# Last attention layer of four: attention probabilities from a second score product instead of from PE transposes

## Chip, cores, metric

One core of one Trainium2 chip. The metric is the device time of the whole kernel in microseconds (us), as the median of several runs. All data are float32.

## What is computed

64 sequences of 128 positions and 160 channels go through four cross-attention layers. In each layer every batch entry b has 77 context tokens of 256 channels, 20 heads of 8 channels, and

```python
q, k, v = x @ Wq, ctx @ Wk, ctx @ Wv          # per head: 128 x 8, n x 8, n x 8
out = softmax(q @ k.T / sqrt(8)) @ v
x = x + out @ Wout + bout
```

Layers 0 to 2 attend over all 77 tokens. Layer 3 (the last) treats the last 4 tokens as image tokens: its text attention runs over the first 73 tokens alone, and a second branch attends over the 4 image tokens with logits that are the sum of the ordinary scores and of a term made from the normalised text output; its result is scaled by a mask per position and added to the text output before the output projection.

## The kernel before

**Units and steps.** The work is cut into units c; unit c is layer c % 4 of batch entry c // 4 - c % 4, so that four consecutive units are layers 0, 1, 2, 3 of four different entries. There are 256 units, c = 0 to 267 with gaps at both ends. Every engine has its own program, a loop over steps t; in step t unit t gets its first scores, unit t - 1 its probabilities, unit t - 2 its product with the values, and unit t - 3 (for the last layer t - 7) its output projection. `raised(...)` gives the semaphore count that says "event done for unit c". Steps are named here by t % 4: in steps 3 the last layer's unit gets its first scores, in steps 0 its probabilities.

**Probabilities, layers 0 to 2.** (1) PE `scores` (L770) writes queries x tokens into PSUM `ps_s`, heads in four quadrants of 32 rows, banks z = 3, 0, 1, 2. (2) DVE `top_of` (L1177, four reductions) takes each head's maximum into a column of `top`. (3) PE `turn_top` (L834) transposes `top`; it waits for all four reductions of its step. (4) The transposed maxima are added to the queries in spare rows of each quadrant: either DVE `add_top` (L1168), or, where `moved(c)` holds (c from 16 to 247), ACT `tops` (L1050) copies them to `top_t` and SP `move_top` (L594) sends them with four DMAs into `q_sb`. The keys hold -1 in these rows (`minus`, added at L1000). (5) PE `exponents` (L804) multiplies again, keys on the partitions this time, in 14 blocks of 32 contracted rows (two records each); the maxima come off in the product. (6) ACT `exps` (L1065) takes the exponential into `p_t`.

**Probabilities, last layer.** `topped` is false for it, so (3) to (5) do not happen. DVE `less_top` (L1192) subtracts the maxima into `probs`, ACT `text_exps` (L1073) takes the exponential in place, PE `turn` (L820) turns `probs` in 14 full transposes, and ACT `exps` only copies (L1063). `probs` is also read by DVE `weigh` (L1217) three steps on. GpSimd `clear` and `mark` (L1390, L1396) write 0 and then 1 in its image columns, once per last-layer unit.

**Order on PE in a step** (`step`, L925 to L974): scores, the turning of older outputs (L904), queries of the next unit (L749), keys (L672, in steps 3 and 0), `product` (L848), `project_out` (L915), values, `gram_wave` (L868/L873, in steps 1 and 2), `turn_top` (L834), then `second` (L804, or L820 in steps 0), `turn_back` (L881), and the rest. `project_rest` (L920, four records, releases `y_psum`) stands in the gaps near the end of `exponents`; where unit t - 1 is a last-layer one, it stands ahead of `turn_top`:

```python
if out(t):
    project_out(k, t)
    if not topped(t - 1):
        project_rest(k, t, 0)
        project_rest(k, t, 1)
```

**Order on DVE in steps 0 and 1.** Step 0: `top_of`, five small steps of the image branch (L1273 to L1285), `new_x` (L1328, L1330; waits for `y_psum`), four more small steps, `results` (L1230, L1238; waits for `turn_back`), seven small steps (L1283 to L1301). Step 1: `top_of` again first.

**SP queue.** In order: `place_values` (L577, v_rows, in steps 0), context, `place_gram`, `share_values`, `move_top`, `next_x` (L531, in steps 0), `store` (L537, in steps 3).

**Start.** ACT issues the loads of keys and queries, then 16 small mask loads (`ld_mask`). DVE needs the masks (L1149) before `minus`, and only then puts the query weights in order (L516); PE's queries wait for that. In step -1 the values of entry 0 follow the queries on PE.

Of the kernel before, what the change touches and what calls it, by code (L numbers as in the profile page):

```python
# [26 lines left out]

BH = 6
GH = 3
GT = GH * T  # L30
GD = GH * D
QUAD = 32
# [33 lines left out]
MOVED = (16, 248)  # L66
# [68 lines left out]
def topped(c):  # L135
    return exists(c) and layer(c) != L - 1
# [101 lines left out]
def build(nc, a):  # L238

    ctx = ExitStack()  # L240
    with ctx:
# [25 lines left out]
        minus = sb("minus", [128, 1])  # L267
        wq_lead_in = sb("wq_lead_in", [128, L * 2 * QROWS])
# [104 lines left out]
        def chunk(kind, g):  # L373
# [6 lines left out]
        ld_v = sem("ld_v")  # L380
        ld_k = sem("ld_k")
# [40 lines left out]
        p_clear = sem("p_clear")  # L422
# [17 lines left out]
        p_marked = sem("p_marked")  # L440
# [61 lines left out]
        VALUES_IN = [(ident[:, :], a["ident"]), (wv[:, :], a["wv"])] + by_row(wo_lead, wo_tail, a["wo"])  # L502
# [4 lines left out]
        N_SET, N_SET_POOL = 18, 5  # L507
        N_LD, N_LD_V, N_LD_Q, N_LD_MASK = 16 * len(REST_IN), 16 * len(VALUES_IN), 16 * len(QUERIES_IN), 16 * 4 * 4
# [11 lines left out]
        def _(sp):  # L520
# [112 lines left out]
        def _(pe):  # L633
# [174 lines left out]

            def turn(k, c):

                pe.wait_ge(p_clear, raised(k, ip, c))
                if not exists(c + 1):
                    pe.wait_ge(s_sub, raised(k, ip, c, per=4))
                for i, z in enumerate(BANKS):
                    pe.wait_ge(x_exp, raised(k, ip, c - 1, per=4, more=i + 1))
                    for j in range(groups_in(z)):
                        for kind in range(2):
                            n, at, _ = chunk(kind, 2 * z + j)
                            to = z * 512 + (2 * j + kind) * S
                            ins = pe.transpose(ps_s[0:n, to:to + S], probs[:, at:at + n], ident[:, :])  # L820
                    ins.then_inc(e_psum, 1)

            def second(k, c):
                if ip(c):
                    turn(k, c)
                else:
                    exponents(k, c)
# [97 lines left out]
            def step(k, t):  # L925
                if k is None and t == -1:
                    pe.wait_ge(w_order, 2 * len(RUNS))
                    pe.wait_ge(ld_v, N_LD_V)
                    pe.wait_ge(setup, N_SET + 2)
                    pe.wait_ge(setup_pool, N_SET_POOL)  # L930
# [24 lines left out]
                if e_values(t):  # L955
                    values(k, t)
# [6 lines left out]
                if exists(t - 1):  # L963
                    second(k, t - 1)
# [8 lines left out]
                if e_values(t):  # L973
                    values_rest(k, t)  # L974
# [5 lines left out]
        def _(act):  # L980
            for tile, src in KEYS_IN:
                act.dma_start(tile, src).then_inc(ld_k, 16)
            for tile, src in QUERIES_IN:
                act.dma_start(tile, src).then_inc(ld_q, 16)
            act.wait_ge(set_mask, 2)
# [7 lines left out]
            act.wait_ge(setup, N_SET + 2)  # L993
# [10 lines left out]
            def image_tokens(k, t):  # L1004
# [39 lines left out]
            def tops(k, c):  # L1044

                act.wait_ge(top_psum, raised(k, topped, c))
                i = (c - 1 if moved(c - 1) else c - 2) % 3
                if moved(c - 1) or moved(c - 2):
                    act.wait_ge(top_ready[i], raised(k, MOVED_IN[i], c - 1, per=64, first=0))
                act.activation(top_t[:, :], ps_q[:, 2 * S:3 * S], ACT.Copy).then_inc(top_evac, 1)  # L1050

            def exps(k, c, i):
# [9 lines left out]
                if ip(c):  # L1062
                    act.activation(to, source, ACT.Copy).then_inc(p_ready, 1)  # L1063
                else:
                    act.activation(to, source, ACT.Exp, scale=SCALE).then_inc(p_ready, 1)  # L1065
# [29 lines left out]
            def step(k, t):  # L1095
                if ip(out_step(t)):
                    image_turned(k, t)
# [15 lines left out]
                if e_values(t):  # L1113
                    values(k, t)
# [9 lines left out]
                if e_values(t):  # L1124
                    values_rest(k, t)
# [6 lines left out]
        def _(dve):  # L1132
            for tile in (mask_k, pick):
                dve.memset(tile[:, :], 0.0).then_inc(set_mask, 1)
# [6 lines left out]
            dve.memset(ones[:, :], 1.0).then_inc(setup, 1)  # L1141
            for i in range(GH):
# [4 lines left out]
            assert len(zeros) + 2 + GH == N_SET  # L1147
# [3 lines left out]
            dve.tensor_scalar(minus[:, :], picked[:, :], -1.0, None, ALU.mult).then_inc(setup, 1)  # L1151
            dve.wait_ge(ld_q, N_LD_Q)
# [55 lines left out]
            def weigh(k, t, i):  # L1208
# [165 lines left out]
        def _(pool):  # L1374
            for tile in (wk, wkip, probs, no_ip, ip_six):
                pool.memset(tile[:, :], 0.0).then_inc(setup_pool, 1)
# [5 lines left out]

            def text_only(ap):
                return ap.rearrange("p (h t) -> p h t", t=T)[:, :, TXT:T]

            def clear(k, c):

                pool.wait_ge(w_ready, raised(k, ip, c - 1, per=4))
                z = no_ip[:, :].rearrange("p (h t) -> p h t", t=NIP)
                pool.tensor_tensor(text_only(probs[:, 0:H * T]), z, z, ALU.mult).then_inc(p_clear, 1)  # L1390

            def mark(k, c):

                pool.wait_ge(e_psum, raised(k, exists, c, per=4))
                one = ones[:, 0:H * NIP].rearrange("p (h t) -> p h t", t=NIP)
                pool.tensor_tensor(text_only(probs[:, 0:H * T]), one, one, ALU.mult).then_inc(p_marked, 1)  # L1396
# [159 lines left out]
```

## Time and profile before

| what | value |
|---|---|
| runs | 2092.51, 2096.82, 2095.51 us; median 2095.51 |
| profiled execution, device time | 2092.44 us |
| its span, first to last instruction | 2090.6 us |
| mean granted PE clock | 0.983 of full speed |
| PE busy (matmul) | 2017.5 us, 97% |
| DVE busy | 1482.3 us, 71% |
| ACT busy | 1109.5 us, 53% |
| GpSimd (POOL) busy | 460.5 us, 22% |

The profile is of one execution. An engine's rows give start, duration, line and tiles; a bracket behind a row says how long the engine sat idle before it and what ended the wait. PE's matmuls overlap, so the distance between starts, not the duration, is what a group costs.

### The profile page before, as it was taken

The numbers are of one execution on the slowest core, as the hardware profiler recorded it, in microseconds if no ns is written. First come the engines' busy times: TensorE is split into PE (matmuls) and PEld (weight loads), VectorE is DVE, ScalarE is ACT, GpSimd is POOL, SyncE is SP. The second block draws the span as 40 slices with busy tenths as digits, with TensorE's granted clock in tenths as the row PEclk, the third lists the DMA queues.
The fourth block names the chain that finished last, engine by engine and source line by source line (L and its number), as shares of the span: only waits on it lengthen the run. The fifth ranks groups of instructions, "written<-read, shape, count | busy, mean of one in ns | idle before, by whom it ended". The sixth has DMA issues, their size and how long they took to land.

```text
span 2090.6 us, 69512 instructions
## 1 busy us (share of the span) xinstructions
PE 2017.5 (97%) x26906; PEld 1725.8 (83%) x26906; DVE 1482.3 (71%) x4466; ACT 1109.5 (53%) x2907; POOL 460.5 (22%) x872
## 2 busy tenths in 40 slices
PE   5899999999999999999999999999999999999975
PEld 3688888888888888888888888888888888888764
DVE  3367777777777777777777777777777777777754
ACT  1355555555555555555555555555555555555431
POOL 1121222222122122222212222222221222222110
PEclk9999999999999999999999999999999999999986
DMA  4112111211211211111111111211112111121000
GB/s 113 55 41 56 47 49 50 54 47 44 55 48 42 56 47 53 47 51 51 43 56 48 48 51 46 54 46 53 49 43 56 47 49 50 47 54 29 24 9 5
DMA packets 107429, 100.28 MB, mean 48 GB/s; under 512 B 41880, under 2 KB 83872, under 8 KB 107104
## 3 DMA queue, kind: packets, MB, share of 16 engines
q1 hardware_dynamic: 105888, 94.37, 16.7%
q8 instruction: 217, 3.56, 0.7%
q10 hardware_dynamic: 1216, 1.47, 0.2%
q14 instruction: 108, 0.88, 0.1%
HBM read 34.13 MB, written 5.41 MB: 19 GB/s over the span
## 4 chain that ended last, share of the span: by engine, by line
PE 94%; DVE 2%; issue 2%; DMA 1%; ACT 0%; ACTq 0%; SPq 0%; POOLq 0%; DVEq 0%; POOL 0%
PE ps_s L770 12%; PE ps_c L848 12%; PE ps_s L804 9%; PE ps_c L915 8%; PE ps_k L672 6%; PE ps_k L868 6%; PE ps_q L749 5%; PE ps_c L904 5%; PE ps_s L820 5%; PE ps_k L697 5%; PE ps_k L873 4%; PE ps_c L881 4%; PE ps_c L920 3%; PE ps_k L700 2%; PE ps_q L834 2%
## 5 line engine op out<-in xcount | busy, mean ns | idle before, releaser
L1177 DVE TENSOR_REDUCE top<-ps_s 128x6 f32<-128x462 f32 (+3 forms) x1024 | 510.8, 543 | 36.5 <-PE ps_s L770 35.4
L1065 ACT ACTIVATE p_t<-ps_s 116x512 f32<-116x512 f32 (+1 forms) x768 | 376.0, 544 | 83.7 <-PE ps_s L804 76.7
L770 PE MATMUL ps_s<-k_blocks,q_sb 32*128 32x231 f32 (+1 forms) x3584 | 318.1, 375 | 1.9 <-ACT p_t L1065 1.9
L848 PE MATMUL ps_c<-p_t,v_rows 116*27 116x128 f32 (+1 forms) x7168 | 279.6, 278 | 6.0 <-ACT p_t L1065 3.5
L1408 POOL TENSOR_TENSOR k_blocks<-k_sb,mask_k 128x231 f32<-128x231 f32 x384 | 211.8, 573 | 265.7 <-PE ps_s L804 243.3
L1217 DVE TENSOR_TENSOR weighted<-ps_k,probs 128x462 f32<-128x462 f32 (+1 forms) x256 | 142.1, 555 | 172.3 <-PE ps_k L873 170.3
L770 PEld LDWEIGHTS ps_s<-k_blocks,q_sb 32*128 32x128 f32 x3584 | 214.1, 184 | 45.1 <-issue 7.9
L848 PEld LDWEIGHTS ps_c<-p_t,v_rows 116*27 116x27 f32 (+1 forms) x7168 | 208.8, 106 | 40.8 <-issue 16.3
L804 PE MATMUL ps_s<-q_sb,k_blocks 32*116 32x128 f32 (+1 forms) x5376 | 221.7, 284 | 8.7 <-DVE probs L1192 8.2
L1093 ACT ACTIVATE o_t<-ps_c 128x256 f32<-128x256 f32 x256 | 98.1, 383 | 238.4 <-PE ps_c L904 173.3
L1417 POOL TENSOR_TENSOR weighted<-weighted 128x720 f32<-128x720 f32 x64 | 92.7, 1449 | 595.3 <-DVE weighted L1217 595.3
L804 PEld LDWEIGHTS ps_s<-q_sb,k_blocks 32*116 32x116 f32 (+1 forms) x5376 | 183.0, 176 | 35.7 <-issue 18.9
L868 PE MATMUL ps_k<-gram,p_t 116*128 116x154 f32 x896 | 197.7, 302 | 4.8 <-DVE weighted L1217 4.6
L915 PE MATMUL ps_c<-o_t,wo_lead 128*128 128x128 f32 x1024 | 183.6, 302 | 2.4 <-ACT o_t L1093 2.4
L915 PEld LDWEIGHTS ps_c<-o_t,wo_lead 128*128 128x128 f32 x1024 | 134.7, 191 | 54.4 <-issue 50.4
L672 PE MATMUL ps_k<-context,wk 128*128 128x154 f32 (+1 forms) x1024 | 156.8, 296 | 9.2 <-POOL wk L516 8.7
L873 PE MATMUL ps_k<-gram,p_t 115*128 115x115 f32 (+1 forms) x896 | 165.3, 265 | 0.0
L920 PE MATMUL ps_c<-o_t,wo_tail 32*128 32x128 f32 x1024 | 163.8, 279 | 0.0
L1078 ACT ACTIVATE u_sb<-ps_c 128x256 f32<-128x256 f32 x256 | 98.1, 383 | 120.7 <-PE ps_c L848 120.7
L1230 DVE RECIPROCAL recip<-ps_c 128x21 f32<-128x21 f32 x256 | 75.6, 295 | 119.1 <-PE ps_c L881 115.0
L672 PEld LDWEIGHTS ps_k<-context,wk 128*128 128x128 f32 x1024 | 140.8, 192 | 9.6 <-POOL wk L516 8.7
L873 PEld LDWEIGHTS ps_k<-gram,p_t 115*128 115x128 f32 x896 | 146.1, 192 | 0.0
(118 smaller groups left out, 3653.4 us busy)
## 6 DMA issues: line engine op xcount, KB each, us to landing
v_rows<-v_img SPq DMA_DIRECT2D x128, 227.4 KB
context<-in_ctx SPq DMA_DIRECT2D x64, 336.0 KB, 3.0
q_sb<-top_t SPq DMA_DIRECT2D x522, 6.0 KB
v_rows<-v_img SPq DMA_DIRECT2D x64, 115.2 KB
v_rows<-v_img SPq DMA_DIRECT2D x64, 112.2 KB
v_rep<-v_dram SPq DMA_DIRECT2D x64, 50.0 KB
gram<-g_img SPq DMA_DIRECT2D x64, 46.3 KB
q_sb<-top_t SPq DMA_DIRECT2D x174, 2.0 KB
```

Of the source, the lines that this page charges most:

```text
L672: ins = pe.matmul(o[:, :, 0:n], w_rows(wk, l, kt, m, 128), cx_pair(p, kt, 0, n), start=kt == 0, stop=kt == 1)
L770: ins = pe.matmul(ps_s[:, z * 512 + j * GT:z * 512 + j * GT + n], q_sb[c % 3][lo:lo + QUAD, j * S:(j + 1) * S], k_blocks[c % 3][lo:lo + QU ...
L804: ins = pe.matmul(ps_s[0:n, to:to + S], k_blocks[c % 3][lo:lo + QUAD, col:col + n], q_sb[c % 3][lo:lo + QUAD, j * S:(j + 1) * S], start=Tr ...
L848: ins = pe.matmul(ps_c[t % 2][32 * (g % 4):32 * (g % 4) + UC, g // 4 * S:(g // 4 + 1) * S], v_rows[b % NC][0:n, v:v + UC], p_t[c % 3][0:n, ...
L868: pe.matmul(ps_k[:, to:to + 2 * T], p_t[c % 3][0:n, at:at + S], gram[b % NX][0:n, 0:2 * T], start=j == 0, stop=False, skip_group_check=True)
L873: ins = pe.matmul(ps_k[:, to:to + m], p_t[c % 3][0:n, at:at + S], gram[b % NX][0:n, 2 * T:2 * T + m], start=False, stop=True, skip_group_c ...
L915: pe.matmul(ps_c[(t - LAG) % 2][:, j * S:(j + 1) * S], o_rows(wo_lead, l, j), o_t[:, 0:S], start=j == 0, stop=False, skip_group_check=True)
L920: ins = pe.matmul(ps_c[(t - LAG) % 2][:, j * S:(j + 1) * S], o_rows(wo_tail, l, j)[TAIL:LEAD, :], o_t[TAIL:LEAD, S:2 * S], start=False, st ...
L1065: act.activation(to, source, ACT.Exp, scale=SCALE).then_inc(p_ready, 1)
L1177: dve.tensor_reduce(top_at(c, z), s.rearrange("p (h t) -> p h t", t=T)[:, :, 0:n], AX.X, ALU.max).then_inc(s_top, 1)
L1217: dve.tensor_tensor(weighted[:, lo * T:hi * T], ps_k[:, 0:(hi - lo) * T], probs[:, lo * T:hi * T], ALU.mult).then_inc(w_ready, 1)
L1408: pool.tensor_tensor(k_blocks[c % 3][:, j * GT:(j + 1) * GT].rearrange("p (h t) -> p h t", t=T), keys_of(l, b // 2)[:, at:at + T].unsqueez ...
```

## The change

Unit 3 of four is handled like the others: `topped(c)` becomes `exists(c)`. `turn` and `second` go; `exponents` is called for every unit, and so `turn_top`, `tops` and `move_top` too. The image tokens are kept out of the last layer's text probabilities by row GB = 30 of each quadrant: the queries' row holds 1 (a column of ones in `top`, moved with the maxima), the keys' row 0 for text tokens and -1e15 for image tokens (`minus_ip`). `text_exps` stays, for `weigh`. `clear` and `mark` go; `probs` is set to 1 once. `move_top` sends 7 rows per quadrant. `moved(c)` holds from 16 to the end. At the start masks are loaded ahead of the queries, the loads of keys go to SP, and the first values are computed ahead of the first queries.

```diff
-MOVED = (16, 248)
+OUT = -1e15
+MOVED = (16, 4 * B + 16)
 def topped(c):
-    return exists(c) and layer(c) != L - 1
+    return exists(c)
...
-        VALUES_IN = [(ident[:, :], a["ident"]), (wv[:, :], a["wv"])] + by_row(wo_lead, wo_tail, a["wo"])
+        VALUES_IN = [(wv[:, :], a["wv"])]
+        OUTPUT_IN = [(ident[:, :], a["ident"])] + by_row(wo_lead, wo_tail, a["wo"])
...
-                    lo, m = QUAD * z + GD, heads_in(z)
+                    lo, m = QUAD * z + GD, GB + 1 - GD
...
+            for tile, src in KEYS_IN:
+                sp.dma_start(tile, src).then_inc(ld_k, 16)
             for b in range(2):
...
+            for tile, src in VALUES_IN:
+                sp.dma_start(tile, src).then_inc(ld_v, 16)
             for to, source in parts(x_in[0], a["x"][0, :, :]):
                 sp.dma_start(to, source).then_inc(ld_x[0], 16)
-            for tile, src in VALUES_IN:
-                sp.dma_start(tile, src).then_inc(ld_v, 16)
...
-                            if j == kind == 0 and not topped(c + 1):
+                            if j == kind == 0 and ip(c + 1):
                                 bank_read(k, c + 1, z)
+                            if j == kind == 0 and ip(c) and not exists(c + 1):
+                                bank_read(k, c, z)
...
-            def turn(k, c):
-                pe.wait_ge(p_clear, raised(k, ip, c))
-                for i, z in enumerate(BANKS):
-                    pe.wait_ge(x_exp, raised(k, ip, c - 1, per=4, more=i + 1))
...
-                            ins = pe.transpose(ps_s[0:n, to:to + S], probs[:, at:at + n], ident[:, :])
...
-                if k is None and t == -1:
+                if t == -1:
+                    pe.wait_ge(ld_v, N_LD_V)
+                    values(k, t)
+                    values_rest(k, t)
                     pe.wait_ge(w_order, 2 * len(RUNS))
...
-                if e_values(t):
+                if e_values(t) and t > 0:
                     values(k, t)
...
                 if exists(t - 1):
-                    second(k, t - 1)
+                    exponents(k, t - 1)
...
-            for tile, src in KEYS_IN:
-                act.dma_start(tile, src).then_inc(ld_k, 16)
-            for tile, src in QUERIES_IN:
-                act.dma_start(tile, src).then_inc(ld_q, 16)
-            act.wait_ge(set_mask, 2)
+            act.wait_ge(set_mask, 5)
+            act.dma_start(mask_k[GB:128:QUAD, :], unit[:, :]).then_inc(ld_mask, 16)
+            act.dma_start(barred[GB:128:QUAD, :], far[:, :]).then_inc(ld_mask, 16)
             for r in range(4):
...
+            for tile, src in QUERIES_IN:
+                act.dma_start(tile, src).then_inc(ld_q, 16)
+            for tile, src in OUTPUT_IN:
+                act.dma_start(tile, src).then_inc(ld_o, 16)
...
-                                   ACT.Identity, bias=minus[:, 0:1])
+                                   ACT.Identity, bias=minus_ip[:, 0:1])
...
-                i = (c - 1 if moved(c - 1) else c - 2) % 3
...
+                last = next((u for u in range(c - 1, c - 5, -1) if moved(u)), None)
...
-                if ip(c):
-                    act.activation(to, source, ACT.Copy).then_inc(p_ready, 1)
-                else:
-                    act.activation(to, source, ACT.Exp, scale=SCALE).then_inc(p_ready, 1)
+                act.activation(to, source, ACT.Exp, scale=SCALE).then_inc(p_ready, 1)
...
+            for tile in top:
+                dve.memset(tile[:, GB:128:QUAD], 1.0).then_inc(setup, 1)
...
-                    dve.wait_ge(p_marked, raised(k, ip, c))
+                    dve.wait_ge(x_exp, raised(k, ip, c, per=4))
...
-                if ip(t):
-                    clear(k, t)
                 if exists(t + 1):
                     keys(k, t + 1)
-                if ip(t - 1):
-                    mark(k, t - 1)
```

## Rows read from the trace of the kernel before

**Rows 1.** Busy time by stretch: stretch, us, engines busy, clock, DMA share, GB/s

```profile
1037.49:1067.87 30.38, 30.38 (x420) 26.16 (x419) 22.78 (x69) 17.28 (x46) 7.02 (x13) 1.00 0.18 50
1905.17:1936.89 31.72, 30.54 (x420) 25.99 (x419) 24.19 (x71) 16.61 (x42) 7.47 (x15) 1.00 0.12 33
```

**Rows 2.** Timeline of PE, one steady cycle: start, us, line, tiles, shapes, count

```profile
1049.82 0.71 PE L920 MATMUL ps_c<-o_t,wo_tail 32*128 32x128 f32 x4
1050.62 1.69 PE L820 MATMUL ps_s<-ident,probs 128*116 128x128 f32 x14
1052.37 1.16 PE L672 MATMUL ps_k<-context,wk 128*128 128x146 f32 x8
...
1057.22 0.31 PE L834 MATMUL ps_q<-ident,top 128*128 128x128 f32 x1
1057.45 0.81 PE L804 MATMUL ps_s<-q_sb,k_blocks 32*116 32x128 f32 x19
...
1058.82 0.43 PE L868 MATMUL ps_k<-gram,p_t 116*128 116x154 f32 x2
```

**Rows 3.** Timeline of DVE, the same cycle, steps 0 and 1

```profile
1050.56 0.35 DVE L1328 SCALAR_TENSOR_TENSOR x_work<-ps_c,bias,x_work 128x128 f32<-128x128 f32 x1 [0.24 <-PE ps_c L920]
...
1052.57 0.29 DVE L1230 RECIPROCAL recip<-ps_c 128x21 f32<-128x21 f32 x1 [0.42 <-PE ps_c L881]
...
1053.35 0.46 DVE L1285 SCALAR_TENSOR_TENSOR rs_y<-rs_u,rs_y 128x24 f32<-128x24 f32 x1
...
1055.11 1.95 DVE L1177 TENSOR_REDUCE top<-ps_s 128x2 f32<-128x154 f32 x4
...
1058.75 0.35 DVE L1328 SCALAR_TENSOR_TENSOR x_work<-ps_c,bias,x_work 128x128 f32<-128x128 f32 x1 [0.67 <-PE ps_c L920]
```

**Rows 4.** Timeline of GpSimd, the same cycle

```profile
1052.67 1.10 POOL L1408 TENSOR_TENSOR k_blocks<-k_sb,mask_k 128x231 f32<-128x231 f32 x2
...
1058.84 1.10 POOL L1408 TENSOR_TENSOR k_blocks<-k_last,mask_k 128x231 f32<-128x231 f32 x2 [4.90 <-PE ps_s L804]
```

**Rows 5.** Timeline of DVE near the end, steps 248 and 249 (moved is false there)

```profile
1912.64 0.18 DVE L1285 SCALAR_TENSOR_TENSOR rs_y<-rs_u,rs_y 128x24 f32<-128x24 f32 x1
...
1915.34 1.95 DVE L1177 TENSOR_REDUCE top<-ps_s 128x2 f32<-128x154 f32 x4
```

**Rows 6.** Timeline of PE near the end, step 249

```profile
1913.80 0.44 PE L904 MATMUL ps_c<-ident,o_sb 128*128 128x128 f32 x2 [0.49 <-DVE o_sb L1238]
...
1917.35 0.33 PE L834 MATMUL ps_q<-ident,top 128*128 128x128 f32 x1 [0.61 <-DVE top L1177]
```

**Rows 7.** Timeline of DVE and PE at the start

```profile
17.74 0.16 DVE L1149 TENSOR_REDUCE picked<-pick 128x1 f32<-128x6 f32 x1 [6.27 <-DMA pick<-in_ident]
...
20.86 1.22 PE L742 MATMUL ps_q<-x_in,wq_tail 32*128 32x128 f32 x4 [9.76 <-DVE wq_tail L516]
...
23.03 1.70 PE L697 MATMUL ps_k<-wv,context 128*77 128x224 f32 x4
...
28.58 1.92 PE L770 MATMUL ps_s<-k_blocks,q_sb 32*128 32x231 f32 x14
```

**Rows 8.** Timeline of SP's DMA issues, the same steady cycle

```profile
1038.77 1.34 SPq L537 DMA_DIRECT2D out_x<-x_out  x3
...
1047.07 3.45 SPq L577 DMA_DIRECT2D v_rows<-v_img  x4
1051.12 3.09 SPq L594 DMA_DIRECT2D q_sb<-top_t  x4
```

**Rows 9.** Timeline of ACT, step 3 of the steady cycle

```profile
1043.60 0.57 ACT L1030 ACTIVATE v_img<-ps_k 77x112 f32<-77x112 f32 x3 [0.46 <-PE ps_k L700]
```

**Rows 10.** DMA issues: KB each, median us from issue to landing

```profile
x_in<-in_x SPq DMA_DIRECT2D x64, 40.0 KB, 1.8
```

**Rows 11.** Timeline of PE at the end, last unit

```profile
2053.24 2.14 PE L820 MATMUL ps_s<-ident,probs 128*116 128x128 f32 x9 [4.05 <-DVE probs L1192]
...
2057.23 1.92 PE L848 MATMUL ps_c<-p_t,v_rows 116*27 116x128 f32 x28 [0.78 <-ACT p_t L1063]
```

More of the change, by code:

```diff
@@ L31 @@
 GD = GH * D
+GB = GD + 6
 QUAD = 32
@@ L267, in build @@
         minus = sb("minus", [128, 1])
+        unit = sb("unit", [4, 2 * GH])
+        far = sb("far", [4, 1])
+        barred = sb("barred", [128, 1])
+        minus_ip = sb("minus_ip", [128, 1])
         wq_lead_in = sb("wq_lead_in", [128, L * 2 * QROWS])
@@ L380, in build @@
         ld_v = sem("ld_v")
+        ld_o = sem("ld_o")
         ld_k = sem("ld_k")
@@ L506, in build @@
                    (mask_vip[:, :], a["mask_vip"])]
-        N_SET, N_SET_POOL = 18, 5
-        N_LD, N_LD_V, N_LD_Q, N_LD_MASK = 16 * len(REST_IN), 16 * len(VALUES_IN), 16 * len(QUERIES_IN), 16 * 4 * 4
+        N_SET, N_SET_POOL = 20, 5
+        N_LD, N_LD_V, N_LD_O, N_LD_Q, N_LD_MASK = 16 * len(REST_IN), 16 * len(VALUES_IN), 16 * len(OUTPUT_IN), 16 * len(QUERIES_IN), 16 * (4 * 4 + 2)
         RUNS = column_runs()
@@ L807, in exponents @@
                                 ins.then_inc(e_psum, 1)
-            def turn(k, c):
-                pe.wait_ge(p_clear, raised(k, ip, c))
-                if not exists(c + 1):
-                    pe.wait_ge(s_sub, raised(k, ip, c, per=4))
-                for i, z in enumerate(BANKS):
-                    pe.wait_ge(x_exp, raised(k, ip, c - 1, per=4, more=i + 1))
[L816 to L819, printed above, removed]
-                            ins = pe.transpose(ps_s[0:n, to:to + S], probs[:, at:at + n], ident[:, :])
-                    ins.then_inc(e_psum, 1)
-            def second(k, c):
-                if ip(c):
-                    turn(k, c)
-                else:
-                    exponents(k, c)
             def turn_top(k, c):
@@ L925, in step @@
             def step(k, t):
-                if k is None and t == -1:
+                if t == -1:
+                    pe.wait_ge(ld_v, N_LD_V)
+                    values(k, t)
+                    values_rest(k, t)
                     pe.wait_ge(w_order, 2 * len(RUNS))
-                    pe.wait_ge(ld_v, N_LD_V)
-                    pe.wait_ge(setup, N_SET + 2)
+                    pe.wait_ge(ld_o, N_LD_O)
+                    pe.wait_ge(setup, N_SET + 3)
                     pe.wait_ge(setup_pool, N_SET_POOL)
@@ L972, in step @@
                     image(k, t)
-                if e_values(t):
+                if e_values(t) and t > 0:
                     values_rest(k, t)
@@ L992, in _ @@
                     act.dma_start(to, source).then_inc(ld_mask, 16)
-            act.wait_ge(setup, N_SET + 2)
+            for tile, src in QUERIES_IN:
+                act.dma_start(tile, src).then_inc(ld_q, 16)
+            for tile, src in OUTPUT_IN:
+                act.dma_start(tile, src).then_inc(ld_o, 16)
+            act.wait_ge(setup, N_SET + 3)
             def keys(k, t):
@@ L1046, in tops @@
                 act.wait_ge(top_psum, raised(k, topped, c))
-                i = (c - 1 if moved(c - 1) else c - 2) % 3
-                if moved(c - 1) or moved(c - 2):
-                    act.wait_ge(top_ready[i], raised(k, MOVED_IN[i], c - 1, per=64, first=0))
+                last = next((u for u in range(c - 1, c - 5, -1) if moved(u)), None)
+                if last is not None:
+                    act.wait_ge(top_ready[last % 3], raised(k, MOVED_IN[last % 3], last, per=64, first=0))
                 act.activation(top_t[:, :], ps_q[:, 2 * S:3 * S], ACT.Copy).then_inc(top_evac, 1)
@@ L1095, in step @@
             def step(k, t):
+                if t == -1:
+                    values(k, t)
+                    values_rest(k, t)
                 if ip(out_step(t)):
@@ L1112, in step @@
                         text_exps(k, t, i)
-                if e_values(t):
+                if e_values(t) and t > 0:
                     values(k, t)
@@ L1123, in step @@
                     keys(k, t)
-                if e_values(t):
+                if e_values(t) and t > 0:
                     values_rest(k, t)
@@ L1132, in _ @@
         def _(dve):
-            for tile in (mask_k, pick):
-                dve.memset(tile[:, :], 0.0).then_inc(set_mask, 1)
+            for tile, value in ((mask_k, 0.0), (pick, 0.0), (barred, 0.0), (unit, 1.0), (far, OUT)):
+                dve.memset(tile[:, :], value).then_inc(set_mask, 1)
             for i, semaphore in enumerate(primed):
@@ L1146, in _ @@
             dve.memset(v[:, :, TRI - 1, UC - 1:UC], 1.0).then_inc(setup, 1)
-            assert len(zeros) + 2 + GH == N_SET
+            assert len(zeros) + 4 + GH == N_SET
             dve.wait_ge(ld_mask, N_LD_MASK)
@@ L1151, in _ @@
             dve.tensor_scalar(minus[:, :], picked[:, :], -1.0, None, ALU.mult).then_inc(setup, 1)
+            dve.tensor_tensor(minus_ip[:, :], barred[:, :], picked[:, :], ALU.subtract).then_inc(setup, 1)
             dve.wait_ge(ld_q, N_LD_Q)
@@ L1374, in _ @@
         def _(pool):
-            for tile in (wk, wkip, probs, no_ip, ip_six):
-                pool.memset(tile[:, :], 0.0).then_inc(setup_pool, 1)
+            for tile, value in ((wk, 0.0), (wkip, 0.0), (probs, 1.0), (no_ip, 0.0), (ip_six, 0.0)):
+                pool.memset(tile[:, :], value).then_inc(setup_pool, 1)
             pool.wait_ge(setup_pool, N_SET_POOL)
@@ L1381, in _ @@
             pool.wait_ge(setup, N_SET)
[L1383 to L1396, printed above, removed]
             def keys(k, c):
```

8 lines of the change are left out of this document (2 added, 6 removed).

## Prediction

> **What bounds the kernel now.** I read the busy time by stretch, then the timelines of PE, DVE, GpSimd and SP over one cycle of four steps, and the two ends. A steady cycle lasts 30.38 us and PE is busy for all of it, DVE for 22.8 [rows 1]; there are some 57 such cycles (steps 20 to 244). So a saving on PE looks like a saving of the kernel. But the timelines show a place where DVE is almost as late as PE. In step 0 DVE waits 0.24 us for `y_psum` (L920) before `new_x`, and 0.42 us for `turn_back` before `results` [rows 3]. From there it runs without a gap through seven small steps and the four reductions of step 1, from 1055.11 to 1057.06. PE starts `turn_top`, which needs those reductions, at 1057.22 [rows 2, 3]. That leaves 0.1 us. Near the end, where DVE has an extra addition per step, this place does stop PE: 0.49 us at L904 and 0.61 us at L834, both for DVE [rows 6]. The reductions there end at 1917.29 and L834 starts at 1917.35: a handoff of 0.06 us [rows 5, 6].
>
> **PE's own work.** In step 0, `project_rest` ahead of the turning starts at 1049.82 and the next keys (L672) at 1052.37: 2.55 us with `turn_top`, 14 transposes and `turn_back` [rows 2]. In step 1 the same stretch with second scores, L834 at 1057.22 to L868 at 1058.82, takes 1.60 us. The change turns the first form into the second: -0.95. Step 3 gets a `turn_top` it lacked: 1057.22 to 1057.45, +0.23. PE's own work falls by 0.72 us per cycle.
> The transposes are 14 records from 1050.62 on, 1.5 us; the second scores with `project_rest` run from 1057.45 for 1.1 us [rows 2]. The Trainium skill (Perfetto Trace Analysis, Transposes) speaks against the exchange: a logical transpose should use the transpose, since it skips arithmetic. By that rule PE would gain nothing but pay the 0.23 of step 3, and rival 1 would end at 2097 instead of 2043; the sum below, which DVE sets, would stay. The rows say that PE does gain, so rival 1 keeps its price.
>
> **What moves: `y_psum`.** This is the edit that the description hardly shows. `project_rest` leaves its place ahead of `turn_top` and goes to the end of `exponents`. `new_x` of step 0, which waits for it, stands in DVE's order ahead of 4 small steps, `results`, 7 small steps and the reductions for which PE waits in step 1. DVE's slack there was 0.24 + 0.42. I follow the new chain from X, the start of `turn_top` in step 0:
> - L834 to L804: 0.23; L804 to `new_x`: 1057.45 to 1058.75, 1.30 [rows 2, 3].
> - `new_x` to `results`: 1050.56 to 1052.57 less the idle 0.42, 1.59 [rows 3].
> - `results` to the reductions: 1052.57 to 1055.11, 2.54; the reductions 1.95; handoff 0.06 [rows 3, 5, 6].
>
> The sum is 7.67 us to `turn_top` of step 1. Before, the same stretch from L920 was 1057.22 - 1049.82 = 7.40, and X itself comes 0.23 later through step 3. So `turn_top` of step 1 comes 7.67 + 0.23 - 7.40 = **0.50 us later per cycle**, though PE could be there 0.72 earlier: it stands idle for 1.2 us. From there to the next X the work is PE's as before.
>
> **GpSimd beside DVE.** One small step (L1285) takes 0.46 us while GpSimd builds keys from 1052.67 to 1053.77; undisturbed it takes 0.18 [rows 3 to 5]. In the new order the key building starts 1.39 after L804 (1057.45 to 1058.84), so at X + 1.62 to X + 2.72. `new_x` ends at about X + 2.3 and the small steps behind it are hit instead of the later ones: one hit of 0.28 again. I keep the sum. None gives 0.22 per cycle, two give 0.78. `clear` and `mark` stood on no path.
> The Trainium skill (SBUF — State Buffer, Who interferes with whom) says that a DVE operation with two SBUF inputs blocks fully against a GpSimd one that reads SBUF, and one with a PSUM input does not. The trace agrees: 0.46 against 0.18 for two SBUF inputs, 0.35 for `new_x` [rows 3, 5]. By it one or two small steps are hit, +0.3 us for the second.
>
> 57 cycles x 0.50 = +28.5 us (0.22 to 0.78: +12.5 to +44.5).
>
> **Queues.** SP gets `move_top` in step 3: 3.1 us, then `store` (1.34 us), then `place_values` (3.45 us), then `move_top` of step 0 [rows 8]. `top_t` of step 3 is copied behind the evacuations that end at 1044.17 [rows 9], so about 1044.4, an estimate; issues run to 1047.5, 1048.9, 1052.4 and 1055.5. Landing is 1.8 us after the last issue starts for x_in [rows 10], about 1056.6; the second scores need it at 1057.95 in my forecast. Twice that landing time still arrives in time within 0.5. Cost nothing, under the cover of the DVE wait; without that cover the scores would start at 1056.7 and lose some 0.1. The unit of step 3 is sent by 1047.5 + 1.1 and needed at 1050.3. ACT gets one copy; it has 13 us idle per cycle [rows 1]. The seventh row costs less than 0.1 us of issue. `text_exps`, `less_top` and `weigh` stay.
>
> **Start.** Scores start at 28.58, after queries from 20.86 and values from 23.03, so 5.55 us of values stand between [rows 7]. They now run in the 9.76 us for which PE waited. The masks, which DVE awaits until 17.74, are issued first, and may land some us earlier, but the query weights come later. I take -7; bounds -1 (the late query weights eat it) and -9.
>
> **End.** Steps 248 to 255 are no longer added on DVE: 31.72 becomes 30.9, -0.8 twice [rows 1]. Three units whose step has little else save about 1 us each on PE, as in a steady cycle. The last unit pays: its transposes started at 2053.24 and the product at 2057.23, 4.0 later [rows 11]. Now copy, four issues (3.1) and landing (1.8 less 0.7) come first, some 4.5 us, and the second scores and exponentials take as long as the old ones: about +4. Together -1 (-4 to +3).
>
> **Sum.** 2092.4 (this execution's device time; span 2090.6) + 28.5 - 7 - 1 = 2112.9. This execution is 3 us under the median of 2095.5; the runs reach from 2092.5 to 2096.8, and I do not lift the sum for that: **2113 us**, 0.8% slower. Under 0.2% (4 us) a measurement cannot tell from no change.
>
> **Rivals.**
> 1. *PE's gain comes through.* For: PE is busy for all of a steady cycle [rows 1]. Against: the four rows of DVE that touch each other [rows 3] and the waits at L904 and L834 [rows 6]. It needs DVE's chain 1.2 us shorter than its durations allow. 57 x -0.72 = -41, with start and end -8: 2043 us. Chance 0.15.
> 2. *SP becomes the bound.* `move_top` of step 0 lands late behind values and stores. It decides once landing takes over 3.1 us after the last issue starts. For: 4.4 us more of issues stand ahead of it. Against: 1.8 us for x_in [rows 10]. At 4 us it adds 0.9 per cycle, 51 us: 2164. Chance 0.05.
> 3. *The delay is absorbed.* With no hit by GpSimd and 0.1 less elsewhere a cycle costs +0.1, and start and end cancel it: 2092 us. Chance 0.08.
>
> The forecast has 0.72. Its own range is 2092.4 + 12.5 - 13 to 2092.4 + 44.5 + 2, so 2092 to 2139; 2092 to 2132 holds most of it and rival 3, about 8 in 10. Faster by more than 0.2%: rival 1 and a little, 0.17. Within 0.2%: most of rival 3 and the lowest end of the forecast, 0.09. Slower: 0.74.
>
> **What would show it.** In the changed profile: steady cycles of 30.9 us instead of 30.38; PE idle about 0.6 us at L904 and 0.6 us at L834 in step 1, both ended by DVE; no idle of DVE ahead of `results` in step 0; PE's busy time down by 0.7 us per cycle beside that; first scores near 21.5 us. A PE without idle time in steady cycles of 29.7 us means rival 1; waits of L804 for a DMA mean rival 2.

## The result, and the profile after

The changed kernel takes 2125.78 us (median of four runs, 2115.4 to 2126.85) against 2094.92 for the kernel before on the same chip: a ratio of 1.0139, interval 1.011 to 1.0168 (the plain quotient of the two medians is 1.0147). It is slower, by more than forecast (2113) and inside the range (2092 to 2132). The profiled execution took 2124.97 us, its span is 2123.2, against 2090.6 before: +32.6 us.

I cut both spans at the first scores of units 20 and 244, which are 56 cycles apart:

| stretch | before | after | difference | forecast |
|---|---|---|---|---|
| start, to unit 20 | 155.14 | 153.35 | -1.8 | -7 |
| 56 cycles | 1719.60 | 1746.65 | +27.05 | +28.5 (57 cycles) |
| unit 244 to the end | 215.9 | 223.2 | +7.3 | -1 |

The commonest cycle takes 30.66 us instead of 30.37 (every sixth has the image tokens in it and is some 2 us longer, in both). The mean over the 56 is 31.19 instead of 30.71. So the sum over the cycles came out as forecast by luck: +0.29 in every cycle, where 0.50 was forecast, and some 0.2 more that only some cycles pay and that was forecast as nothing.

A usual cycle in the busy time by stretch (columns as in [rows 1]):

```profile
1058.37:1089.03 30.66, 29.99 (x434) 25.49 (x434) 22.76 (x68) 17.48 (x46) 6.47 (x11) 1.00 0.18 51
```

PE is idle for 0.67 us of it; before it was idle for nothing [rows 1]. PE's timeline of steps 0 and 1 of that cycle, which answers to [rows 2], says where:

```profile
1061.73 0.27 PE L825 MATMUL ps_q<-ident,top 128*128 128x128 f32 x1
1061.93 0.81 PE L815 MATMUL ps_s<-q_sb,k_blocks 32*116 32x128 f32 x19
...
1063.30 1.16 PE L681 MATMUL ps_k<-context,wk 128*128 128x146 f32 x8
...
1069.38 0.33 PE L825 MATMUL ps_q<-ident,top 128*128 128x128 f32 x1 [0.61 <-DVE top L1176]
```

The keys (L681) follow `turn_top` by 1.57 us, where L920 to L672 took 2.55. Then PE stands still 0.61 us at `turn_top` of step 1, for DVE's reductions. DVE's timeline of the same steps, as [rows 3]:

```profile
1063.22 0.35 DVE L1327 SCALAR_TENSOR_TENSOR x_work<-ps_c,bias,x_work 128x128 f32<-128x128 f32 x1 [0.90 <-PE ps_c L911]
...
1063.98 0.45 DVE L1279 SCALAR_TENSOR_TENSOR rs_t<-rs_x,rs_y 128x24 f32<-128x24 f32 x1
...
1065.12 0.29 DVE L1229 RECIPROCAL recip<-ps_c 128x21 f32<-128x21 f32 x1
...
1067.38 1.95 DVE L1176 TENSOR_REDUCE top<-ps_s 128x2 f32<-128x154 f32 x4
```

DVE waits 0.90 us for the late `y_psum` and then not once: neither `results` (L1229) nor the reductions have a bracket. One small step is hit by GpSimd, 0.45 us instead of 0.18. From X at 1061.73 to `turn_top` at 1069.38 it is 7.65 us.

PE's waits between 155 and 1850 us (us in total, times, longest). The kernel before has no line in this view, and PE is busy for all 1695 us.

```profile
PE ps_q L825 <- DVE top L1176: 33.8, 55, 0.9
PE ps_s L815 <- DMA q_sb<-top_t: 9.4, 15, 1.1
```

The first line is the forecast wait, once in each of 55 cycles. The second is one that I had priced at nothing: in 15 cycles the second scores of step 1 wait for the maxima to land. One of them, on SP and PE:

```profile
526.68 2.84 SPq L544 DMA_DIRECT2D out_x<-x_out  x3
529.56 3.23 SPq L584 DMA_DIRECT2D v_rows<-v_img  x4
532.84 3.80 SPq L601 DMA_DIRECT2D q_sb<-top_t  x4
...
536.58 0.33 PE L825 MATMUL ps_q<-ident,top 128*128 128x128 f32 x1 [0.60 <-DVE top L1176]
...
537.91 0.81 PE L815 MATMUL ps_s<-q_sb,k_blocks 32*116 32x128 f32 x19 [1.01 <-DMA q_sb<-top_t]
```

`top_t` of step 0 was ready on ACT at 529.5. SP took it up at 532.84, when `store` and `place_values` had been issued, and the send itself took 3.80 us of issue, so that PE lost 1.01 us on top of the 0.60 for DVE.

### The profile page after: what moved, and what is told of

It reads as the page before. It is cut to its first block, busy times and chain, and to the rows that moved or that the text cites. A ratio compares the mean times of both kernels' runs of the same rounds, so it can differ in the third digit from the quotient of the medians.

```text
span 2123.2 us, 71731 instructions
## 1 busy us (share of the span) xinstructions
PE 2000.5 (94%) x27866; PEld 1689.3 (80%) x27866; DVE 1477.3 (70%) x4462; ACT 1126.5 (53%) x2979; POOL 425.3 (20%) x744
## 3 DMA queue, kind: packets, MB, share of 16 engines
q1 hardware_dynamic: 115424, 98.25, 17.2%
## 4 chain that ended last, share of the span: by engine, by line
PE 69%; DVE 11%; SPq 9%; issue 6%; DMA 2%; ACT 1%; ACTq 1%; POOL 0%; DVEq 0%; POOLq 0%
PE ps_s L815 11%; PE ps_s L779 9%; PE ps_c L839 8%; PE ps_c L906 5%; SPq L601 5%; PE ps_k L859 5%; PE ps_k L706 4%; PE ps_q L758 4%; PE ps_k L864 4%; DVE top L1176 4%; PE ps_k L681 3%; PE ps_c L895 3%; PE ps_c L872 3%; SPq L584 3%; DMA q_sb<-top_t 2%
## 5 line engine op out<-in xcount | busy, mean ns | idle before, releaser
L1058 ACT ACTIVATE p_t<-ps_s 116x512 f32<-116x512 f32 (+1 forms) x1024 | 501.3, 544 | 105.0 <-PE ps_s L815 99.9
L1176 DVE TENSOR_REDUCE top<-ps_s 128x6 f32<-128x462 f32 (+3 forms) x1024 | 510.6, 543 | 33.9 <-PE ps_s L779 33.1
L779 PE MATMUL ps_s<-k_blocks,q_sb 32*128 32x231 f32 (+1 forms) x3584 | 337.7, 376 | 2.8 <-ACT p_t L1058 2.3
L815 PE MATMUL ps_s<-q_sb,k_blocks 32*116 32x128 f32 (+1 forms) x7168 | 298.6, 286 | 16.2 <-DMA q_sb<-top_t 14.1
L815 PEld LDWEIGHTS ps_s<-q_sb,k_blocks 32*116 32x116 f32 (+1 forms) x7168 | 246.7, 178 | 56.5 <-issue 29.7
L779 PEld LDWEIGHTS ps_s<-k_blocks,q_sb 32*128 32x128 f32 x3584 | 231.6, 185 | 47.5 <-issue 8.4
L1046 ACT ACTIVATE top_t<-ps_q 128x128 f32<-128x128 f32 x246 | 67.8, 276 | 207.3 <-PE ps_q L825 168.1
L681 PE MATMUL ps_k<-context,wk 128*128 128x154 f32 (+1 forms) x1024 | 157.0, 296 | 8.5 <-DMA context<-in_ctx 8.0
L911 PE MATMUL ps_c<-o_t,wo_tail 32*128 32x128 f32 x1024 | 158.2, 274 | 0.0
L1392 POOL TENSOR_TENSOR k_blocks<-k_last,mask_k 128x231 f32<-128x231 f32 x128 | 70.7, 573 | 414.8 <-PE ps_s L815 414.8
L681 PEld LDWEIGHTS ps_k<-context,wk 128*128 128x128 f32 x1024 | 140.9, 193 | 8.9 <-POOL wk L523 8.0
```

The source lines that it names most:

```text
L681: ins = pe.matmul(o[:, :, 0:n], w_rows(wk, l, kt, m, 128), cx_pair(p, kt, 0, n), start=kt == 0, stop=kt == 1)
L779: ins = pe.matmul(ps_s[:, z * 512 + j * GT:z * 512 + j * GT + n], q_sb[c % 3][lo:lo + QUAD, j * S:(j + 1) * S], k_blocks[c % 3][lo:lo + QU ...
L911: ins = pe.matmul(ps_c[(t - LAG) % 2][:, j * S:(j + 1) * S], o_rows(wo_tail, l, j)[TAIL:LEAD, :], o_t[TAIL:LEAD, S:2 * S], start=False, st ...
L1176: dve.tensor_reduce(top_at(c, z), s.rearrange("p (h t) -> p h t", t=T)[:, :, 0:n], AX.X, ALU.max).then_inc(s_top, 1)
L1392: pool.tensor_tensor(k_blocks[c % 3][:, j * GT:(j + 1) * GT].rearrange("p (h t) -> p h t", t=T), keys_of(l, b // 2)[:, at:at + T].unsqueez ...
```

## Experiments

Theory: two independent delays. DVE's chain, lengthened by the late `y_psum`, costs every cycle 0.3 us; SP's queue, with 4 more issues in step 3 ahead of `place_values`, costs some cycles 0.2 to 1.1 us. Rival 1: the second scores themselves are dearer than the transposes. Rival 2: only one of the delays is real and the other is its echo.

All kernels ran beside the kernel before (2095 to 2097 us on each chip). "Usual cycle" is the commonest, the waits are PE's between 155 and 1850 us in all. A ratio can differ a little from the quotient of the two medians (1.0135 for e9). The last four columns are from one profiled execution each.

| kernel | us | ratio (interval) | usual cycle | mean of 56 | wait for DVE | for DMA |
|---|---|---|---|---|---|---|
| before | 2095 | 1 | 30.37 | 30.71 | 0 | 0 |
| changed | 2125.78 | 1.0139 (1.011 to 1.0168) | 30.66 | 31.19 | 33.8 | 9.4 |
| e1 | 2117.91 | 1.0094 (1.0065 to 1.0122) | 30.51 | 31.08 | 0 | 11.5 |
| e2 | 2096.34 | 1.0007 (0.9987 to 1.0027) | none | 30.78 | 0 | 36.7 |
| e3 | 2108.4 | 1.0053 (1.0034 to 1.0072) | 30.66 | 31.02 | 34.0 | 2.3 |
| e4 | 2154.26 | 1.0266 (1.0251 to 1.0281) | 31.30 | 31.61 | 33.4 | 0 |
| e5 | 2124.17 | 1.0132 (1.0109 to 1.0155) | 30.66 | 31.23 | 33.9 | 9.9 |
| e6 | 2062.46 | 0.9836 (0.982 to 0.9852) | 29.73 | 30.27 | 0 | 11.5 |
| e7 | 2066.71 | 0.9868 (0.9841 to 0.9895) | 29.73 | 30.21 | 0 | 8.3 |
| e8 | 2050.7 | 0.9786 (0.9764 to 0.9808) | 29.73 | 30.10 | 0 | 3.3 |
| e9 | 2125.46 | 1.0164 (1.0124 to 1.0205) | 30.66 | 31.16 | 33.9 | 7.7 |

**e1_rest_ahead:** the changed kernel with `project_rest` back ahead of `turn_top` in step 0.

```diff
-                                if out(t):
+                                if out(t) and not ip(c):
                                     project_rest(k, t, kind)
...
-                    if not topped(t - 1):
+                    if not topped(t - 1) or ip(t - 1):
                         project_rest(k, t, 0)
```

> The changed kernel with project_rest of step 0 back ahead of turn_top. Theory (y_psum came late, so DVE came late): new_x starts 0.74 us after L911 again, DVE's chain to turn_top of step 1 is 0.74 + 1.59 + 2.54 + 1.95 + 0.06 = 6.9 us, PE's own work 0.50 us shorter than before, so without transfers a cycle of 30.1 us. But the scores of step 1 would then come 0.5 to 0.8 us before their maxima have landed, so the DMA wait grows in place of the DVE wait: cycles of 30.4 to 30.9 us, in all 2100 to 2115 us, PE's wait for DVE at turn_top gone. Rival (the place of project_rest is without importance): cycles as in the changed kernel, plus 0.3 us of PE for the unpacked project_rest, 2125 to 2140 us.

The wait for DVE is gone. Step 0 takes 6.78 us instead of 6.01, step 1 6.71 instead of 7.62. So the place of `project_rest` makes the wait. But it gains only 0.15 us per cycle: put back, its four records cost PE 0.77 us of step 0, which they did not cost in the gaps of `exponents`. The wait for the DMA stays. The usual cycle is 0.14 us longer than before though PE has no wait in it: with `project_rest` outside the gaps the exchange makes PE's work no shorter.

**e2_small_ahead:** the other way to the same end, small steps 8 to 11 of the image branch ahead of `new_x`, where DVE had waited 0.90 us.

```diff
                 if ip(t - 5):
-                    image_branch(k, t - 5, 3, 8)
+                    image_branch(k, t - 5, 3, 12)
                 if out(t) and not ip(out_step(t)):
                     new_x(k, t)
-                if ip(t - 5):
-                    image_branch(k, t - 5, 8, 12)
```

> The changed kernel with DVE's four small image steps of step 0 ahead of new_x, where DVE idles for y_psum. Theory: DVE's chain behind y_psum gets 0.87 us shorter, the waits of PE for DVE in step 1 go or shrink below 0.2 us, and the landing of the maxima, 0.3 us before it was needed in a typical cycle, becomes the bound: 0.25 us less per cycle, 2111 us (2105 to 2116). Were the DMA no bound: 0.7 us less per cycle, 2086 us. Rival (DVE's order without importance): 2125 us.

The wait for DVE is gone here too, but PE's waits view has one line, and it has grown:

```profile
PE ps_s L815 <- DMA q_sb<-top_t: 36.7, 48, 2.1
```

PE now reaches the second scores 0.9 us earlier in each cycle and finds the maxima not landed in 48 places. This is the send that I had put under "the cover of the DVE wait". I had said that without it 0.1 would be lost. The fastest cycle is 29.72, the longest 32.7, and the median of those without image tokens is 30.49. The ten runs go from 2083.8 to 2111.1 us, and the profile is of the fastest.

**e3_tops_first:** the other delay alone, on SP.

```diff
-                if e_values(t - 1):
-                    place_values(k, t - 1)
                 if e_six_load(t):
...
                     move_top(k, t)
+                if e_values(t - 1):
+                    place_values(k, t - 1)
```

> The changed kernel with SP's place_values of step 0 behind move_top instead of ahead of it. Theory (two waits in step 1, DVE in every cycle, DMA in some): the cycles above 30.7 us go, their surplus of 0.26 us on average with them, 2110 us; PE still waits 0.6 us for DVE at turn_top and cycles stay at 30.6 to 30.7 us. Rival A (SP is the only cause): back to cycles below 30.0 us, 2085 us or less. Rival B (SP without importance): 2125 us.

```profile
PE ps_q L825 <- DVE top L1176: 33.8, 55, 0.9
PE ps_s L815 <- DMA q_sb<-top_t: 2.3, 5, 1.1
PE ps_c L895 <- DVE o_sb L1237: 0.2, 1, 0.2
```

The wait for DVE is untouched and the one for the DMA nearly gone; the mean cycle falls by 0.17 us, the usual one not at all. The two delays have separate causes. They are not independent: in e2, without the wait for DVE, the one for the DMA is four times as long.

**e4_rest_late:** the suspected cost alone in the kernel before: `project_rest` of step 0 behind the transposes, nothing else.

```diff
-                    if not topped(t - 1):
+                    if not topped(t - 1) and not exists(t - 1):
                         project_rest(k, t, 0)
...
                     second(k, t - 1)
+                if out(t) and ip(t - 1):
+                    project_rest(k, t, 0)
+                    project_rest(k, t, 1)
```

> The kernel before, with its transposes, but project_rest of step 0 behind them: the one edit alone, larger. Theory: y_psum comes 1.7 us later (turn_top and 14 transposes), DVE absorbs 0.42 us, PE is stopped at turn_top of step 1: +1.18 us per cycle (0.9 to 1.5), 57 times, 2160 us (2145 to 2180). PE's own work is the same. Rival (y_psum's time without importance): 2095 us.

```profile
PE ps_q L834 <- DVE top L1180: 33.4, 54, 0.9
```

With the transposes in place and no new DMA, a late `y_psum` by itself brings the wait of the changed kernel and costs 0.93 us per usual cycle (forecast 1.18), of which 0.62 is this wait. It takes no second score to make this wait.

**e6_both:** the edits of e2 and e3 together.

> Edits: in the changed kernel the small image-branch steps 8 to 11 go ahead of new_x on DVE (as in e2), and place_values goes behind move_top on SP (as in e3). Theory (two separate waits, DVE's chain and the landing of the maxima, and nothing else above PE's own work): no PE wait for DVE or DMA in step 1 or step 0, every steady cycle at PE's own 29.7 us, 1 us less than the changed kernel, and 2057 us in all (2050 to 2065). Rival A (a third cause sets the cycles of e2): cycles stay above 30.2 and the time at or above 2080. Rival B (the two edits take away the same wait): the gain is that of e2 alone, near 2090.

1.6% faster than the kernel before. The usual cycle is 29.73 us, PE's own time, so the change as a whole is not dearer for PE, against rival 1; by e1 this hangs on `project_rest` standing in the gaps. The two gains are more than additive: the mean cycle falls by 0.92 us, where e2 alone took 0.41 and e3 alone 0.17, since each wait had in part covered the other. But a wait for the maxima is left, 9.4 us (the table has 2.1 for `v_rows` with it). It has moved from steps 1 to steps 2 (5 times, 4.9 us between units 20 and 244) and steps 3 (11 times, 4.2 us). SP and PE in a step 2:

```profile
828.42 3.20 SPq L584 DMA_DIRECT2D v_rows<-v_img  x4
831.66 2.92 SPq L538 DMA_DIRECT2D x_in<-in_x  x3
834.63 3.32 SPq L601 DMA_DIRECT2D q_sb<-top_t  x4
...
840.37 0.81 PE L815 MATMUL ps_s<-q_sb,k_blocks 32*116 32x128 f32 x19 [1.14 <-DMA q_sb<-top_t]
```

Step 1's maxima were on ACT at 831.55. Now `place_values` and the next x stand ahead of them, and the three loads of x took 2.92 us of issue right behind `v_rows`, where the three in the kernel before take 1.32.

**e8_x_later:** e6, and `next_x` in step 1 behind `move_top`.

```diff
-                if t % 4 == 0 and 1 <= (t + 8) // 4 < B:
-                    next_x(k, (t + 8) // 4, t)
+                if t % 4 == 1 and 1 <= (t + 7) // 4 < B:
+                    next_x(k, (t + 7) // 4, t - 1)
```

> Edits: those of e6, and next_x (three loads of x, 2.9 us of SP's issue time) goes from the end of step 0, behind place_values, to step 1 behind move_top. Theory (in e6 place_values and next_x together, 6.1 us, stand ahead of step 1's move_top and make it late): of the 9.4 us for which PE waited for the maxima between 155 and 1850 us in e6 most goes, steps 2 fall back to 7.99 us in every cycle; 5 to 8 us less than e6, near 2056. Rival (a queue full to that degree only moves its wait on): the waits appear in another step and the time stays at 2062.

```profile
PE ps_s L815 <- DMA q_sb<-top_t: 2.7, 7, 0.7
PE ps_c L839 <- DMA v_rows<-v_img: 0.6, 2, 0.4
```

2050.7 us, 2.1% faster than the kernel before and the fastest of all; I had expected 2056. Steps 2 fall back to 7.99 us in all but two cycles, and the waits in steps 3 fall to 6, 2.4 us: the wait did not move on to another step.

**e5_end_added:** the end alone, in the changed kernel.

```diff
-MOVED = (16, 4 * B + 16)
+MOVED = (16, 248)
```

> Edit: in the changed kernel moved(c) ends at 247 again, so the last 20 units get their maxima added by DVE and not sent by DMA. Theory (the send costs the last unit 4.3 us): the last unit's stretch, from its first scores to the end, falls from 46.8 us to about 42.5; steps 248 to 255 take DVE additions again and the two steps 1 there grow by some 0.8 us each. Together about -2 to -3 us against the changed kernel, near 2123. Rival (the send is hidden, and the end is longer for its granted clock alone): the last unit's stretch stays near 46.8 and the kernel is some 2 us slower than the changed one.

The last unit took 43.2 us instead of 46.8, so the send does cost it 3.6. But the total stayed (2124.17): the stretch from unit 263 to 267 grew from 28.0 to 35.1 us at a granted clock of 0.55 against 0.76.

**e7_both_end:** e6 with the same edit.

> Edits: those of e6 and that of e5 (moved ends at 247). Theory: what e6 takes, less 2 us for the last unit, about 2055; the fastest of all. Rival (the end is set by the granted clock, not by the send): the same as e6 or 2 us slower.

Not the fastest: 4 us slower than e6, nearer to the rival (0 to 2 us slower) than to the theory, though the two intervals overlap a little. The same two stretches, last units of e7 in the busy time by stretch:

```profile
1987.72:2022.24 34.52, 27.09 (x194) 21.77 (x193) 14.39 (x47) 8.19 (x19) 3.19 (x5) 0.55 0.03 7
2022.24:2065.40 43.16, 22.97 (x132) 18.12 (x131) 20.07 (x70) 6.23 (x15) 3.36 (x3) 0.50 0.02 5
```

The second stretch won 3.6 us over e6 (46.8), the first lost 8.1 (e6: 26.4 at 0.81).

**e11_e7_again:** the same kernel, profiled once more.

> The kernel of e7 itself, a second profile. Theory (the 34.5 us between the first scores of units 263 and 267 in e7, against 26.4 in e6, was a lower granted clock that comes and goes between executions): it may come out at 26 to 28 here. Rival (it comes from the additions on DVE): 34.5 again.

2068.27 us, and 34.52 us again at 0.55. So the low clock there is no chance of one execution. Whether the additions bring it is open: the kernel before has them as well and took 26.84 us at 0.81, and e1 has none and took 34.5 at 0.57.

**e10_changed_again:** the changed kernel, profiled once more.

> The changed kernel itself, a second profile. Theory (the landing of the maxima and the clock at the end differ between executions of one program): steps 0 of 6.34 and the 0.9 us wait for DVE in step 1 come back to 0.05 us; the waits for the maxima's DMA (9.4 us between 155 and 1850) and the stretch from the first scores of unit 263 to those of unit 267 (28.0 us) may come out some us different. Rival: they are the same too.

2121.27 us. The wait for DVE came back as 33.8 us in 55 places, the one for the DMA as 7.1 in 13 instead of 9.4 in 15; the mean cycle is 31.20. The end was 218.9 us instead of 223.2, the difference lying where the clock was 0.86 and 0.81 instead of 0.80 and 0.76.

**e9_values_behind:** the start alone: the first values behind the first queries again, masks still first.

```diff
                     pe.wait_ge(ld_v, N_LD_V)
-                    values(k, t)
-                    values_rest(k, t)
...
-                if e_values(t) and t > 0:
+                if e_values(t):
```

> Edit: in the changed kernel the first values go back behind the first queries, on PE and on ACT; the masks stay first in the queue. Theory (what the start gained came from the 5.6 us of values that fill the wait for the query weights): queries start near 21.3 us, first scores near 29.0 instead of 25.6, total 2 to 3 us more than the changed kernel, 2128. Rival (the gain came from the masks): first scores stay at 25.6.

First scores at 29.17 us. PE's timelines of the start, the changed kernel's first:

```profile
17.11 1.75 PE L706 MATMUL ps_k<-wv,context 128*77 128x224 f32 x4 [6.72 <-ACT k_sb L996]
...
22.72 1.22 PE L751 MATMUL ps_q<-x_in,wq_tail 32*128 32x128 f32 x4
...
25.56 1.92 PE L779 MATMUL ps_s<-k_blocks,q_sb 32*128 32x231 f32 x14 [0.47 <-ACT q_sb L1038]
```

```profile
21.47 1.19 PE L751 MATMUL ps_q<-x_in,wq_tail 32*128 32x128 f32 x4 [11.13 <-DMA wo_tail<-in_wo]
...
29.17 1.15 PE L779 MATMUL ps_s<-k_blocks,q_sb 32*128 32x231 f32 x8
```

At the first scores the order of the values is worth 3.6 us, and the other start edits cost 0.6 (29.17 against 28.58 [rows 7]). The total can't tell: 2125.46 us, with runs from 2117.4 to 2138.5, against 2125.78, where I had expected 2128. The values could not start before 17.11: the keys' PSUM bank, which they share, is emptied with a bias that needs the masks.

## Why the prediction was right, and where not

**PE's own work: right, by partly wrong terms.** Forecast -0.72 per cycle; the usual cycle of e6 and e8 is 29.73, -0.64. Step 0 gave 1.08 instead of 0.95. Of this 0.77 is the place of `project_rest` in the gaps and 0.31 the exchange of the transposes itself (e1 against the changed kernel and the one before). `turn_top` in step 3 cost 0.11 (8.87 to 8.98 us) instead of the 0.23 that I had read from the distance to its neighbour. What I missed stands in step 1, in e8's PE and ACT timelines:

```profile
1032.16 1.96 ACT L1058 ACTIVATE p_t<-ps_s 116x256 f32<-116x256 f32 x4 [0.39 <-PE ps_s L815]
...
1033.83 1.05 PE L779 MATMUL ps_s<-k_blocks,q_sb 32*128 32x231 f32 x12
...
1035.15 0.44 PE L895 MATMUL ps_c<-ident,o_sb 128*128 128x128 f32 x2
```

The last layer's exponentials end at 1034.1, after step 1's first scores have begun, and the scores reuse those banks. From the first score to L895 it takes 1.32 us, where it took 0.99 before, when the copies ended 0.4 us ahead of the scores. That is +0.33; -1.08 + 0.11 + 0.33 = -0.64. The code has the first scores take each bank only behind `p_ready`, which the exponentials raise, and the kernel before has both cases already: 1.35 us (median) in its steps 3, where the exponentials end 0.32 us after the scores have begun, and 0.99 in its steps 0, where they end 0.13 ahead. Still, that the reused banks make the difference is read from the timelines; no run took it apart. With these terms the exchange without the packing costs PE 0.13 per cycle (-0.31 + 0.11 + 0.33), which is e1's +0.14. Whether `project_rest` could have been packed among the transposes too was not tried.

**DVE's chain: the mechanism and its length right, its entry wrong.** X to `turn_top` of step 1 was forecast as 7.67 and measured as 7.65: 1.49 + 1.90 + 2.26 + 2.00, where I had 1.53 + 1.59 + 2.54 + 2.01. The second and the third differ, by +0.31 and -0.28: GpSimd's hit moved ahead of `results`, as forecast. The step that failed is "X itself comes 0.23 later through step 3": step 3 gave 0.11, and X comes 0.09 sooner behind the step's first scores (3.36 against 3.45 for L920), because `turn_top` follows L915 at once. Thus 0.02 + 0.25 = +0.27 per cycle instead of 0.50, against +0.29 measured. The entry was off by 0.21, and that is the difference between 0.50 and 0.29. e1 and e4 show the mechanism by itself. PE's forecast 0.6 at L904 was 0.33, seen in its weight loads alone (18.1 us in 55 cycles for L895).

**Queues: wrong.** "Cost nothing" was +10.8 us: 27.05 less 56 times 0.29. e3 took most of it away (0.17 us in the mean cycle, 9.4 us over 56). The 10.8 are 9.4 us of waits and, in one cycle, 1.3 us of a lower granted clock behind such a wait (below). What failed is the sum of issue times, each term a typical one. The median issue of a send rose from 0.74 to 0.78 us with seven rows in place of six, its mean to 0.81; issues of x took up to 1.8 us where they stood right behind `v_rows` (e6), and `store` took 2.84 in the late cycle where 1.34 stood in the sum. SP's issues take 23.7 us of a mean cycle now, 19.4 before (the durations of its queue's records summed and divided by 56). My margin of 1.3 us was overrun in 15 cycles of 56. Rival 2, to which I gave 0.05, was this mechanism; it did not become the bound, but without DVE's wait as a cover it costs 36.7 us in e2 and not my 0.1 per cycle.

**Start: wrong.** -7 was -3.0 at the first scores and -1.8 by unit 20 (the latter good to some 2 us: e10 and e5, with the same program up to there, took 153.6 and 151.7 us to unit 20, the changed kernel 153.35). I had counted the values as filling the whole wait. They wait for `k_sb`, thus for the masks, and end only at 22.7, 1.5 us after the query weights are in order.

**End: the parts right, the sum not.** The steady part of it, units 244 to 257, went from 101.1 to 98.25 (forecast: -0.8 twice, and about 1 us less for each of three units), the last unit from 42.5 to 46.8 at the same clock of 0.54, +4.3 (forecast +4). Between them lie 5.9 us that I had no term for. The changed kernel's stretches of units 257 to 263, 263 to 267 and from there on:

```profile
1998.25:2048.39 50.14, 42.35 (x417) 34.19 (x416) 29.86 (x90) 15.44 (x39) 5.49 (x11) 0.80 0.05 12
2048.39:2076.39 28.00, 20.34 (x193) 15.82 (x192) 14.03 (x46) 8.47 (x20) 3.18 (x5) 0.76 0.03 8
2076.39:2123.20 46.81, 22.12 (x132) 17.61 (x131) 19.65 (x69) 6.28 (x16) 3.36 (x3) 0.54 0.03 6
```

e9, whose program is the same from there on, has 44.4 us at 0.92 for the first and 25.7 at 0.87 for the second. A difference of 8 us between the same instructions is the clock's. That most of these 5.9 are the clock's too is likely and not shown: the second profile of the changed kernel (e10) has 47.4 and 26.4 at 0.86 and 0.81, 1.5 us over the kernel before (45.4 and 26.8 at 0.89 and 0.81).

**The signs.** Of those that the prediction named, three came: PE idle for 0.6 us at `turn_top` of step 1, no idle of DVE ahead of `results`, and longer cycles (30.66 us, where 30.9 stood). PE's busy time fell by 0.37 us per cycle and not by 0.7 (1719.60 to 1698.63 over 56), the first scores stand at 25.56 and not at 21.5, and waits of the second scores for a DMA, the sign of rival 2, came in 15 cycles.

**The total: in the range, in part by luck.** The steady part is right within 1.5 us only because a term that was 12 us too large (DVE's) stands beside one of 10.8 that was put at nothing (the queue's). Start and end came 5.2 and 8.3 us dearer than forecast; with the 1.5 that the cycles were cheaper this is the 12 us between the profiled execution and the sum. The total was nearest to the forecast's own mechanism, and rival 1 was right about what lay behind it: three orderings away (those of e2, e3 and e8), PE's gain does come through, 2051 us against the 2043 that it named.

## What to carry to other kernels

When an instruction is moved, follow who releases whom for a whole cycle, and look at the work that can fill the new wait: four small steps moved ahead of `new_x`, with the send put first in its queue, turned 0.29 us of loss per cycle into 0.64 of gain. A wait that covers another must be costed as if the cover were gone, with the longest issue times of the queue and not the typical ones. A DMA queue issues in order, so what a late consumer needs goes ahead of what has a whole cycle of time, and a reordering is right only when it is checked for the next send too, as e6 and e8 show.

## What the runs showed of the hardware that I had not expected

- An issue on SP's queue has no fixed price: loads of x cost 0.42 us each as a rule, but 1.81 in the slowest tenth where they stood right behind the 227 KB transfers of `v_rows`, and 0.44 again in the slowest tenth once `move_top` stood between (e8).
- The granted clock moved the end by up to 8 us between kernels with the same instructions there. The last unit of e2 had the same instructions as the changed kernel's and took 42.0 us at 0.66 against 46.8 at 0.54:

```profile
2040.00:2082.00 42.00, 17.34 (x132) 13.51 (x131) 19.65 (x69) 6.29 (x16) 3.37 (x3) 0.66 0.03 7
```

TensorE has been half idle since unit 257 there. In e2 it is at the level of 1.2 GHz from 2043.3 to 2057.0, at that of 2.4 until 2067.2, and at the lower again from there on; in the changed kernel it stays at the lower level from 2079.8 to the end. The clock came out the same in two profiles of e7 and within 0.06 in two of the changed kernel, but differently in kernels that differ only in earlier stretches. What decides it stays open.

- Waits of PE can cost more than their length. In one cycle of the changed kernel PE stood still twice within 2 us, and the granted clock was 0.50, the level of 1.2 GHz, for the next 3.4 us:

```profile
1630.63 0.33 PE L825 MATMUL ps_q<-ident,top 128*128 128x128 f32 x1 [0.60 <-DVE top L1176]
1631.91 0.81 PE L815 MATMUL ps_s<-q_sb,k_blocks 32*116 32x128 f32 x19 [0.94 <-DMA q_sb<-top_t]
...
1632.70:1636.10 3.40, 3.40 (x30) 2.97 (x26) 1.66 (x6) 1.94 (x4) 1.11 (x2) 0.50 0.05 11
```

That cycle is 2.2 us longer than the usual one, 1.3 more than the DMA wait in it. The second profile (e10) has three such stretches, again with 1.3 us each beyond the wait. The kernel before, e3, e6 and e8 have none in their 56 cycles.
